# Context's norm moved to GpSimd, and the order of context, K, V and maxima changed in the prologue

**Profile.** How to read it: one execution, slowest core, us unless ns; L and a number is a source line. 1 busy time by engine, 2 the same in 40 slices (tenths; PEclk the granted TensorE clock), 3 DMA queues, 4 the chain that set the end, 5 groups by cost and what they waited for, 6 DMA issues and landing times.

```text
span 328.6 us, 6101 instructions
## 1 busy us (share of the span) xinstructions
PE 321.5 (98%) x2219; PEld 216.8 (66%) x2219; DVE 252.4 (77%) x398; ACT 213.8 (65%) x310; POOL 271.0 (82%) x183
## 2 busy tenths in 40 slices
PE   7899999999999999999999999999999999999996
PEld 6676665565748475656657484757594649888785
DVE  6989579989869796979687786969666366589475
ACT  2566587684949494856758495959443745587963
POOL 5749999998978996998788888879798799688673
PEclk9999999999999999999999999999999999999999
DMA  5370000101020111011010101110101106300531
GB/s 141 95 204 0 2 0 8 46 20 32 4 64 4 49 19 33 4 35 31 21 34 19 34 18 35 18 33 5 36 6 31 32 4 177 112 2 0 151 127 47
DMA packets 23730, 14.28 MB, mean 43 GB/s; under 512 B 13579, under 2 KB 18889, under 8 KB 23701
## 3 DMA queue, kind: packets, MB, share of 16 engines
q1 hardware_dynamic: 23405, 13.76, 16.0%
q10 hardware_dynamic: 296, 0.13, 0.1%
HBM read 13.15 MB, written 0.74 MB: 42 GB/s over the span
## 4 chain that ended last, share of the span: by engine, by line
PE 91%; DVE 3%; ACT 2%; issue 1%; DMA 1%; POOL 1%; DVEq 0%; ACTq 0%
PE xo L602 23%; PE sc L578 22%; PE sc L487 6%; PE sc L488 5%; PE sc L489 5%; PE mx L528 3%; PE xo L528 3%; PE sc L588 2%; PE mx L704 2%; PE xo L704 2%; PE sc L602 2%; PE mx L488 2%; PE mx L487 2%; PE mx L489 2%; PE mx L817 1%
## 5 line engine op out<-in xcount | busy, mean ns | idle before, releaser
L1567 POOL TENSOR_TENSOR psum_acc<-psum_acc,probs 111x1024 f32<-111x1024 f32 x40 | 98.6, 2466 | 5.0
L951 ACT ACTIVATE probs<-sc 111x1024 f32<-111x1024 f32 x94 | 93.6, 1027 | 11.8 <-PE sc L588 7.0
L578 PE MATMUL sc<-q_pair,k_pair 64*111 64x512 f32 x564 | 85.7, 408 | 0.1
L602 PE MATMUL xo<-probs,v_sb 111*64 111x512 f32 x360 | 80.6, 596 | 0.0
L1160 DVE TENSOR_REDUCE part_max<-mx 128x4 f32<-128x888 f32 x48 | 51.6, 1075 | 34.4 <-PE mx L528 34.2
L602 PEld LDWEIGHTS xo<-probs,v_sb 111*64 111x64 f32 x360 | 24.5, 137 | 44.1 <-issue 43.1
L578 PEld LDWEIGHTS sc<-q_pair,k_pair 64*111 64x111 f32 x564 | 42.3, 171 | 14.5 <-issue 3.9
L1567 POOL TENSOR_TENSOR psum_acc<-probs 111x1024 f32<-111x1024 f32 x16 | 38.4, 2399 | 16.1 <-ACT probs L951 16.0
L1160 DVE TENSOR_REDUCE part_max<-xo 128x4 f32<-128x888 f32 x45 | 48.7, 1082 | 0.8
L955 ACT COPY o_t<-xo 128x512 f32<-128x512 f32 x15 | 8.8, 586 | 54.4 <-PE xo L602 54.4
L1574 POOL TENSOR_TENSOR psum_acc<-psum_acc,normed 111x1024 f32<-111x1024 f32 x12 | 28.6, 2382 | 12.7 <-DVE normed L1182 12.7
(11 more groups left out here) (301 smaller groups left out, 647.2 us busy)
## 6 DMA issues: line engine op xcount, KB each, us to landing
spread<-score_rows SPq DMA_DIRECT2D x16, 256.0 KB, 5.0
recips<-recip_rows SPq DMA_DIRECT2D x30, 128.0 KB, 2.9
w_raw<-in_L_ffn_W SPq DMA_DIRECT2D x8, 128.0 KB, 2.2
wv_raw<-in_L_xattn_Wkv SPq DMA_DIRECT2D x4, 128.0 KB, 2.7
wout_sb<-in_L_xattn_Wout SPq DMA_DIRECT2D x1, 512.0 KB
wqk_raw<-in_L_xattn_Wq SPq DMA_DIRECT2D x7, 64.0 KB, 1.9
wqk_raw<-in_L_xattn_Wkv SPq DMA_DIRECT2D x7, 64.0 KB, 2.1
x_tok<-in_x SPq DMA_DIRECT2D x2, 128.0 KB, 2.5
```

Source lines behind the costliest of these rows:

```text
L578: mm = pe.matmul(tile_ps(s, kt)[0:KP, h, :], k_pair[r, s % QKB, k_part, at], q_pair[r, s % QKB, q_part, :], start=(fresh and k_part + q_pa ...
L602: mm = pe.matmul(out_ps(s)[h * HD:(h + 1) * HD, :], v_sb[0:KP, s // 2 % 2, kt, at:at + HD], probs[0:KP, e % RING, h, :], start=(kt == 0), ...
L951: act.activation(probs[0:KP, e % RING, :, :], tile_ps(s, kt)[0:KP, :, :], ACT.Exp).then_inc(exp_done, 1)
L1567: pool.tensor_tensor(psum_acc[0:KP, s % 2, :, :], first, probs[0:KP, e % RING, :, :], ALU.add) \
```

**Old kernel.**

| what | value |
|---|---|
| median of the runs | 330.28 us |
| the profiled execution | 330.34 us |
| its span | 328.6 us |
| TensorE matmul busy | 321.5 us (98%) |
| GpSimd busy | 271.0 us (82%) |
| VectorE busy | 252.4 us (77%) |
| ScalarE busy | 213.8 us (65%) |
| granted TensorE clock | 0.9 or more of full speed in each of the 40 slices |
| first score products of step 0 start at | 19.98 us |
| matmul busy in 9 to 14 us, in 20 to 27 us | 4.31 of 5.00 us, 6.80 of 7.00 us |

**Computes.**

```python
x = layer_norm(x, ln_m_g, ln_m_b)            # x here is the context, 154 rows
lat = layer_norm(latents, ln_l_g, ln_l_b)    # latents: 512 normalised rows of x
q = lat @ Wq
kv_input = jnp.concatenate([x, lat], axis=1) # 666 rows of keys and values
k, v = jnp.split(kv_input @ Wkv, 2, axis=-1)
dots = jnp.einsum('bhid,bhjd->bhij', q, k) * scale
attn = jax.nn.softmax(dots, axis=-1)
out = jnp.einsum('bhij,bhjd->bhid', attn, v)
# ... heads joined, out @ Wout, residual, then 8 experts with the 2 best per row
```

**Modification.** The norm of the first batch's context goes from VectorE to GpSimd, where it stands ahead of the first difference of keys, with a semaphore of its own. GpSimd then splits the weights of pair 1 and the first low part of kd ahead of V's weights. TensorE turns the context ahead of the first group of maxima instead of behind it, with one filler product instead of two. It projects step 1's longer part of K ahead of the second half of V, and turns the maxima of step 0 ahead of the shorter part of K. ScalarE's order follows: the copy of Q and of the first K go ahead of kd's high part, and step 1's K ahead of V's second half.

```diff
@@ -55,7 +55,7 @@
 ON_POOL = range(5, 15)
 SB = 3
 SCALED = B * E - 3
-NORMED0 = QT + CT
+NORMED0 = QT
 RSTDS = B + 2
 VARS = 2 * B + 1
 PAIRED = range(2, STEPS - 2)
@@ -237,6 +237,7 @@
         rstd_ready = sem("rstd_ready")
         normed_ready = sem("normed_ready")
         normed1_ready = sem("normed1_ready")
+        ctx_normed = sem("ctx_normed")
         norm_turned = sem("norm_turned")
         kv_ready = sem("kv_ready")
         ctx_gained = sem("ctx_gained")
@@ -625,7 +626,10 @@
                     pe.matmul(bank, ident[:, :], ident[:, :], start=True, stop=True)
 
             def turn_inputs(b, n, to):
-                pe.wait_ge(normed1_ready if b else normed_ready, n + 1)
+                if n >= QT and not b:
+                    pe.wait_ge(ctx_normed, n - QT + 1)
+                else:
+                    pe.wait_ge(normed1_ready if b else normed_ready, n + 1)
                 r = P if n < QT else CP
                 return pe.transpose(to, normed[0:r, b, n, :], ident[0:r, 0:r])
 
@@ -659,12 +663,12 @@
             project_first(pj, 0, N).then_inc(q_ready, 1)
             pe.wait_ge(cols_ready, 1)
             project_base(o_ps)
-            keep_awake(2)
-            pe.wait_ge(q_hi_done, 1)
-            lead(0, 0, mx)
             for n in range(QT, QT + CT):
                 mm = turn_inputs(0, n, sc[:, 0, 1, (n - QT) * CP:(n - QT + 1) * CP])
             mm.then_inc(norm_turned, 1)
+            keep_awake(1)
+            pe.wait_ge(q_hi_done, 1)
+            lead(0, 0, mx)
             lead(0, 1, sc[:, 1])
             pe.wait_ge(kd_lo_done, 1)
             project_k(0, 0, sc[:, 0, 0, :])
@@ -686,16 +690,16 @@
             lead(0, 4, mx)
             pe.wait_ge(max_done, 4)
             lead(0, 5, sc[:, 1])
+            pe.wait_ge(k_lo_done, 2)
+            project_k(1, 0, o_ps)
             pe.wait_ge(kv_hi_ready, 3)
             pe.wait_ge(kv_lo_pool, 1)
             pe.wait_ge(v_copied, 1)
             project_v(0, 1, sc[:, 0])
-            pe.wait_ge(k_lo_done, 2)
-            project_k(1, 0, o_ps)
             pe.wait_ge(max_done, 5)
             keep_awake(2, mx[:, 0, 0:P])
+            turn_max(0, mx[:, 0, :])
             project_k(1, 1, mx[:, 1, :])
-            turn_max(0, mx[:, 0, :])
             pe.wait_ge(v_copied, 2)
 
             def out_project(b, bank, pairs):
@@ -975,10 +979,10 @@
                 act.copy(kv_hi[:, 0, at], kv_t[:, 0, at]).then_inc(kv_hi_ready, 1)
             act.wait_ge(wv_loaded, 16)
             act.copy(wv_hi[:, 0, :], wv_raw[:, :]).then_inc(wv0_hi_ready, 1)
-            kd_high(0, slice(0, KB), 1)
             q_high(0, pj)
             act.wait_ge(base_ready, 1)
             act.copy(k_pair[:, 0, 0, 0:KB], o_ps[:, 0:KB]).then_inc(base_hi_done, 1)
+            kd_high(0, slice(0, KB), 1)
             g = E * HC
             act.wait_ge(cols_ready, 1)
             act.wait_ge(norm_turned, 3)
@@ -991,8 +995,8 @@
             q_high(1, pj)
             k_high(0, 1, o_ps)
             copy_v(0, 0, sc[:, 0])
+            k_high(1, 0, o_ps)
             copy_v(0, 1, sc[:, 0])
-            k_high(1, 0, o_ps)
             k_high(1, 1, mx[:, 1, :])
 
             def second_inputs():
@@ -1239,8 +1243,6 @@
                 dve.wait_ge(kv_hi_ready, i + 1)
                 dve.tensor_tensor(kv_lo[:, 0, at], kv_t[:, 0, at], kv_hi[:, 0, at].bitcast(F32),
                                   ALU.subtract).then_inc(kv_lo_ready, 1)
-            dve.wait_ge(rstd_ready, 3)
-            apply_norm(0, input_tiles(0)[QT:])
             q_low(0, pj)
             dve.wait_ge(base_hi_done, 1)
             dve.tensor_tensor(k_pair[:, 0, 1, 0:KB], o_ps[:, 0:KB], k_pair[:, 0, 0, 0:KB].bitcast(F32),
@@ -1491,13 +1493,18 @@
                                    ALU.subtract).then_inc(kd_lo_done, 1)
 
             rstd_of(0, QT, QT + CT, 3)
+            pool.wait_ge(rstd_ready, 3)
+            for n in range(CT):
+                pool.tensor_scalar(normed[0:CP, 0, QT + n, :], ctx_tok[:, 0, n, :], moments[0:CP, 0, QT + n, 0:1],
+                                   rstd[0:CP, 0, QT + n:QT + n + 1], ALU.subtract, ALU.mult) \
+                    .then_inc(ctx_normed, 1)
             pool.wait_ge(kv_ready, 2)
             kd_first(slice(0, KB))
+            split_qk(1)
+            kd_low_first(slice(0, KB), 1)
             pool.wait_ge(wv0_hi_ready, 1)
             pool.tensor_tensor(wv_lo[:, 0, :], wv_raw[:, :], wv_hi[:, 0, :].bitcast(F32), ALU.subtract) \
                 .then_inc(wv0_split, 1)
-            kd_low_first(slice(0, KB), 1)
-            split_qk(1)
             pool.wait_ge(ctx_gained, 1)
             kd_first(slice(KB, KD))
             pool.wait_ge(kv_hi_ready, 3)
```

**Predicted.** TensorE, nearly without gaps after the first 21 us, carries any shift of step 0's first scores to the end. GpSimd's chain +1.0 us, V's filled wait -0.35, about +0.65 us: 331.0 us, range 330.1 to 331.6.

**Outcome.** Slower: a run takes 0.99% more time than it did.

The changed kernel takes 333.63 us (333.06 to 333.91, 4 runs), the kernel before 330.33 us (330.13 to 330.79, 4 runs): the ratio is 1.0099, with a 95% interval of 1.0087 to 1.0112. It is slower by 3.3 us. The span of the profiled execution went from 328.6 to 331.8 us.

A forecast was written before the change was run, and what follows sets the result against it.

The forecast's parts named there:

- The norms lengthen GpSimd's chain and the second difference part of K starts about 1.0 us later: Prologue, GpSimd: two norms of 0.79 us each, less 0.51 us idle, start project_k(0, 1) near 15.1 us, from 14.08.
- VectorE loses 1.38 us of work, but little is won by it: Prologue, VectorE: what follows the removed work waits for Q's copy on ScalarE, so at most 0.1 us is won.
- K of step 1 fills the wait for V's copy and gives 0.35 us back: TensorE, ahead of V's second half: step 1's K fills the 0.35 us wait for the copy of V's first half.
- Sum: +0.65 us at the first scores: Step 0's first scores: +1.0 us from GpSimd's chain, -0.35 us from V's wait, about +0.65 us, giving 331.0 us.
- The late part of K is a delay, and every duration stays what the rows before say: Prologue, after project_k(0, 1): the late K, +1.0 us in the sum, pushes the fourth maxima group and both halves of V.
- The strongest way to the other side was 329.6 us, if VectorE's maxima ruled: Prologue: VectorE's maxima order hides the late kd, scores come 0.65 us sooner; chance of faster by over 0.2%: 0.12.

**Why the prediction was wrong: right about the chain, blind to the clock.**

I forecast 331.0 us, within 330.1 to 331.6, slower by 0.65 us. It became 333.63 us. The direction was right, and the size was missed by a factor of five.

**The main cause of the measured outcome** is TensorE's granted clock, which fell to 0.50 (1.2 GHz) from 14.84 to 21.66 us, after the context's norm on GpSimd had kept TensorE waiting 1.1 us ahead of the first difference part of K and then 0.7 us ahead of the second. With throw-away products (`keep_awake`) in the first of these gaps the clock stayed at 0.999 or 1.000 and the kernel took 331.22 us in place of 333.63, though GpSimd's work was no shorter. With two throw-away calls in the second gap alone, one and the same kernel took 330.76 to 331.33 us in six of ten runs, where the mean clock was 0.998 or more, and 333.30 to 333.78 us in three, where it was 0.990 or less, with one run between (332.25 us at 0.995): the clock is worth 2.3 us. With the norm put back on VectorE and every other order of the change kept, the kernel took 329.79 us beside 330.24 of before, a ratio of 0.9986 (0.9976 to 0.9996). So the norm on GpSimd is the root of both parts of the loss: 2.3 us through the clock, and 0.8 to 1.0 us through the later K (331.08 to 331.29 us at a kept clock, against before). Against the kernel with the norm put back, the second part is 1.3 to 1.5 us, as the orders of the change without the norm's move were a small gain of 0.45 us.

The steps one by one:

- *The norms lengthen GpSimd's chain and the second difference part of K starts about 1.0 us later.* Right in size, with some luck: it started at 15.21 in place of 14.08 us, 1.13 us later. The two norms took 1.84 us, where 1.58 were reckoned from the same instructions in batch 1, one 0.79 and one 1.06 us. Most of this excess was made good by GpSimd's low part of V's weights, which took 0.73 us in place of 0.92 and of which the forecast said nothing.
- *VectorE loses 1.38 us of work, but little is won by it.* Right in kind. After VectorE had split x, it stood idle 1.11 us until ScalarE's copy of Q, and its first maxima began at 11.54 us in both kernels. The sooner turn brought the context's scaled rows 0.40 us earlier (11.34 in place of 11.74 us), and GpSimd took them up only at 13.43 us.
- *K of step 1 fills the wait for V's copy and gives 0.35 us back.* The wait of 0.35 us was gone in the trace. With only this order and the sooner turn of the maxima, and none of the rest of the change, the first scores moved from 19.98 to 19.70 us and the kernel took 329.80 us beside 330.24, a ratio of 0.9991 whose interval (0.9979 to 1.0002) just includes no gain.
- *Sum: +0.65 us at the first scores.* At a kept clock this term was close. The kernel with two filler calls in the second gap, with both difference parts of K starting where they start in the changed kernel, had its first scores at 20.88 us, 0.90 us later than before, and its six runs at a mean clock of 0.998 or more have a median of 331.08 us, 0.8 us above the 330.28 of before. My 331.0 us is the time of this kernel where its clock doesn't fall.
- *The late part of K is a delay, and every duration stays what the rows before say.* This is the step that failed. The sum took each wait as lost time and held the clock at 1.00. But in the changed kernel the first scores came at 23.64 us in place of 20.88: 2.76 us more, from longer products alone: from 15.21 us to the first scores both kernels issue the same 44 products without a wait, in 8.43 us and in 5.67. The first difference part of K was left out of the sum; it had no wait before and got one of 1.12 us, since its low part stands behind the same two norms on GpSimd, and now behind the split of pair 1's weights in place of that of V's. That was the longer of the two gaps. The change also takes one filler call away, which I gave no weight; the kernel with the norm put back lacks it too and kept the clock in all ten runs, so its absence without the norm's move isn't enough.
- *The strongest way to the other side was 329.6 us, if VectorE's maxima ruled.* It did not come: the maxima waited 0.72 and 1.51 us for TensorE in the changed kernel, and still 0.28 us in the trace with two filler calls in the second gap, where the clock was kept. The outcome that my range missed lay on the same side as my forecast.

The Trainium skill, page "TensorE: Matmul & The Clock Gate", section "What's actually happening", says that the array's clock is gated to one of two levels by a monitor of how busy it has lately been. The trace agrees: the rows show 1.00 and 0.50, and the lower level followed the stretch in which TensorE was busy 1.38 of 2.50 us. The same page, section "Terms", gives the penalty as about the time at the lower level times the share of the clock taken away. By it 6.82 us at 0.50 cost an estimated 3.4 us; the traces show 2.76 us at the first scores. The first 0.37 us of the stretch are a wait, and the rest did not take twice as long: the products from 15.21 us to V's second half took 6.19 us there and 3.53 us at the kept clock, 1.75 times as long. So here the page's estimate is too high, and the measurement decides.

What stays open is how the two gaps work together. In the changed kernel, with both open, the clock fell in all four runs. With the first filled and the second open it was kept in all eight and all ten runs, and the kernel with the norm back has a gap like the second (0.65 us) and kept it in all ten. With the second filled and the first open it fell in three of ten runs and in part in a fourth. So the first gap counts for more, and the second seems to add to it (four of four runs against three or four of ten). Why one execution loses the clock and the next doesn't, and whether one longer gap at another place would do the same, isn't shown.

**What to carry to other kernels.**

When a change makes TensorE wait in a prologue, count each new wait twice: as delay, and as a risk for the clock of what follows. Look at every point at which the moved work is consumed, not only at the latest one, and put the engine's busy time in the stretch beside that of before. If the mean granted clock of the result is below that of before, even 0.990 against 1.000, find the slice first and explain the rest afterwards; a few throw-away products in the gap tell the two causes apart. Look at the time and clock of every run and not only at the median, as one kernel can show both outcomes, and compare the length of one product in both traces, as the clock column can read 1.00 over products that are slow.

**What the runs showed that I had not expected.**

- Between its first product at 1.57 us and the fall TensorE had no wait longer than 1.12 us. The clock then stayed at 0.50 for 6.82 us, though TensorE was busy 6.45 us of them.
- Close to the edge, one kernel shows both outcomes: three of ten runs lost the clock for the full price and one for about half of it (332.25 us at 0.995), six not at all.
- The clock column doesn't show every slow stretch. Sixteen filler products at the start of the kernel before took 3.77 us, and sixteen at 11.60 us in the kernel with eight filler calls in the first gap took 2.05 us, both under a clock column of 1.00. In the profiled execution of the kernel with the norm put back on VectorE, products stayed long until about 10.8 us, and it was the slowest of its ten (330.89 us, the others 329.69 to 330.00). That the two belong together is likely and not shown, as the other nine have no trace.
- Each filler call of 128 x 128 in fp32 is two products in the trace and held TensorE for 0.26 us (16 products, 2.05 us). A filling that is too long is itself a delay: eight calls moved the first difference part of K from 12.84 to 13.41 us.
- The norm of 77 x 128 took GpSimd 1055 ns the first time and 791 ns the second. The first ran while VectorE split x (8.12 to 9.1 us); whether that is the reason wasn't tried.
